# Layer 2: the FFN's inner rows quantised two steps a head over twelve heads, turned in the last three heads, and the last four bands turned two ahead

## The diff under test

VectorE runs a step of the quantisation at every second item (two a head) in heads 1 to 12, done by head 13. `turn_hidden` runs at the second item of heads 13, 14 and 15; `by_places` has no later call then, so its wait on the kept rows goes, and each turn waits for the one before to be kept. The four `down` groups run at the last item and the three drain rounds behind it. The loop on TensorE ends after the drain, and the last four bands, the last `attend` and the turning of the inverse sums stand in a written-out order, in which a band is turned before the one ahead of it is attended.

```diff
-        NORM_FROM, NORM_AT = 1, 9
-        HIDDEN_AT, DOWN_AT = [NT * h + 2 for h in (10, 11, 12)], [NT * h + 2 for h in (13, 14)] + [ITEMS - 3, ITEMS - 1]
+        NORM_FROM, NORM_AT = 1, 13
+        HIDDEN_AT, DOWN_AT = [NT * h + 1 for h in (13, 14, 15)], range(ITEMS - 1, ITEMS + 3)
...
-                    if n % NT and NORM_FROM * NT <= n < NORM_AT * NT:
+                    if n % 2 == 1 and NORM_FROM * NT <= n < NORM_AT * NT:
                         next(steps, None)
...
                     if h:
                         pe.wait_ge(*places_kept.at(h))
-                    for c, n in enumerate(HIDDEN_AT):
-                        if h == n // NT + LEAD + 1:
-                            pe.wait_ge(*hidT_kept.at(c + 1))
...
-                def turn_hidden(c, h):
-                    pe.wait_ge(*places_kept.at(h + 1))
+                def turn_hidden(c):
                     if c == 0:
+                        pe.wait_ge(*places_kept.at(HN))
                         pe.wait_ge(*hid_quantised.at(1))
+                    else:
+                        pe.wait_ge(*hidT_kept.at(c))
...
-                for n in range(ITEMS + NT * LAG + 3):
+                for n in range(ITEMS + 3):
...
                     if n in HIDDEN_AT:
-                        turn_hidden(HIDDEN_AT.index(n), n // NT + LEAD)
+                        turn_hidden(HIDDEN_AT.index(n))
                     if n in DOWN_AT:
                         down(DOWN_AT.index(n))
-                    if n == ITEMS + 3:
-                        turn_inverse()
-                    if n == ITEMS + 5:
-                        spread_inverse()
...
+                late = HN - LAG
+                turn_band(late)
+                turn_band(late + 1)
+                attend(HN - 1)
+                attend_band(late)
+                turn_inverse()
+                turn_band(late + 2)
+                attend_band(late + 1)
+                spread_inverse()
+                turn_band(late + 3)
+                attend_band(late + 2)
+                attend_band(late + 3)
```

## The computation

```python
def fp4_linear(x, w):            # blocks of 16: scale = max|x|/6, values on an 8-step grid
    return jnp.einsum('bsk,nk->bsn', fp4_quant_dequant(x), fp4_quant_dequant(w))
...
att = einsum('bhtd,bhsd->bhts', q, k) * scale + einsum('bhtd,tsd->bhts', q, embk[rel])
att = softmax(where(causal, att, -inf))
y = (einsum('bhts,bhsd->bhtd', att, v) + einsum('bhts,tsd->bhtd', att, embv[rel])) @ w_proj
...
h = silu(fp4_linear(x, w_gate)) * fp4_linear(x, w_up)      # h: 512 x 352, the inner rows
ffn = fp4_linear(h, w_down)                                # h is quantised here
```

## Where the time went without the edit

| | before |
|---|---|
| time, median of 3 (range) | 491.05 us (489.14 to 491.27) |
| the profiled execution's own time | 489.86 us |
| its span, slowest core (all cores) | 487.6 us (481.2 to 487.6) |
| granted TensorE clock, slowest core | 0.953 |
| busy: TensorE / VectorE / ScalarE | 422.8 / 322.2 / 263.3 us |
| first `by_places` of the loop (head 0) | 264.10 us |
| last exponential of the loop ends | about 347.4 us |
| first instructions of layer 3 | about 367 us |

### One profiled run, no edit

How to read it: one execution, slowest core, us unless ns; L and a number is a source line. 1 busy time by engine, 2 the same in 40 slices (tenths; PEclk the granted TensorE clock), 3 DMA queues, 4 the chain that set the end, 5 groups by cost and what they waited for, 6 DMA issues and landing times. The chain is left out here.

```text
span 487.6 us, 8584 instructions; the slowest of 8 cores (481.2 to 487.6 us)
## 1 busy us (share of the span) xinstructions
PE 422.8 (87%) x2958; PEld 300.7 (62%) x2958; DVE 322.2 (66%) x806; ACT 263.3 (54%) x663; POOL 70.4 (14%) x138
## 2 busy tenths in 40 slices
PE   2799999999999979989696868869847999999994
PEld 1466756776779557988373646547634566777543
DVE  1579898999874745787655899847424657672117
ACT  3455767686665556664234666877513622215770
POOL 2113334235222102230430000000001000000000
PEclk9999999999999989999559899999978999999998
DMA  5976000000000290000359899999576660000000
GB/s 119 249 176 172 25 22 3 22 24 22 1 23 23 51 262 12 1 0 1 70 158 234 217 247 292 238 256 230 131 215 219 200 114 1 1 1 6 1 0 23
DMA packets 66904, 49.53 MB, mean 102 GB/s; under 512 B 7271, under 2 KB 62619, under 8 KB 66715
## 3 DMA queue, kind: packets, MB, share of 16 engines
q1 hardware_dynamic: 65806, 48.19, 38.5%
q10 hardware_dynamic: 864, 0.79, 0.6%
q0 software_dynamic: 192, 0.01, 0.0%
HBM read 30.81 MB, written 18.09 MB: 100 GB/s over the span
## 5 line engine op out<-in xcount | busy, mean ns | idle before, releaser
L1766 ACT ACTIVATE c_prob<-c_pS,c_low 128x128 f32<-128x128 f32 (+1 forms) x64 | 35.0, 547 | 20.9 <-DVE c_low L1670 20.8
L2270 ACT ACTIVATE d_hid<-d_pX 128x512 f32<-128x512 f32 x32 | 18.9, 598 | 44.3 <-PE d_pX L2340 44.3
L1883 PE MATMUL c_pT<-c_ident,c_prob 128*128 128x128 f32 x160 | 29.6, 285 | 4.4 <-ACT c_probT L1773 3.6
L2340 PE MATMUL d_pX<-d_xnT,wup 128*128 128x512 f32 x64 | 31.7, 608 | 1.0 <-ACT d_hid L2270 1.0
L2351 PE MATMUL d_pX<-d_wdown,d_hid 128*128 128x128 f32 x224 | 29.6, 279 | 0.0
L1026 PE MATMUL a_pG<-a_projected,a_wg 128*128 128x512 f32 x48 | 26.0, 623 | 3.5 <-DVE a_act_in L532 3.5
L2351 PEld LDWEIGHTS d_pX<-d_wdown,d_hid 128*128 128x128 f32 x224 | 27.0, 192 | 1.9 <-issue 1.0
L2289 ACT ACTIVATE d_probT<-d_pX 128x512 f32<-128x512 f32 (+1 forms) x48 | 20.9, 569 | 8.4 <-PE d_pX L2384 5.0
L757 ACT ACTIVATE a_prob<-a_pS,a_low 128x128 f32<-128x128 f32 (+3 forms) x32 | 16.9, 527 | 15.5 <-DVE a_low L544 15.5
L1033 PE MATMUL a_pU<-a_projected,a_wu 128*128 128x512 f32 x48 | 24.7, 597 | 0.1
L2193 DVE TENSOR_REDUCE d_low<-d_pY 128x1 f32<-128x256 f32 (+3 forms) x42 | 19.6, 486 | 7.6 <-PE d_pY L2328 7.5
(11 more groups left out here) (450 smaller groups left out, 1130.0 us busy)
## 6 DMA issues: line engine op xcount, KB each, us to landing
band_dram<-c_prob SPq DMA_DIRECT2D x32, 192.0 KB, 3.5
c_rel<-rel_dram SPq DMA_DIRECT2D x26, 192.0 KB, 4.6
rel_dram<-c_by_place SPq DMA_DIRECT2D x16, 256.0 KB, 3.8
c_band<-band_dram SPq DMA_DIRECT2D x16, 256.0 KB, 4.9
x_all<-x SPq DMA_DIRECT2D x8, 256.0 KB, 6.0
rel_dram<-a_beside SPq DMA_DIRECT2D x8, 256.0 KB, 4.2
ln_rows<-a_ln SPq DMA_DIRECT2D x8, 256.0 KB, 2.4
wup<-L_upT SPq DMA_DIRECT2D x8, 256.0 KB, 6.5
```

Of the source, the lines that this page charges most:

```text
L1766: act.activation(prob[:, h % 3, at_prob(n):at_prob(n) + k_of(n)], pS[:, n % SB, 0:k_of(n)], ACT.Exp, bias=low[:, n:n + 1], scale=-1.0, acc ...
L1883: last = pe.transpose(pT[:, bank_of["item", n], u * P:(u + 1) * P], prob[:, n // NT % 3, at_prob(n) + u * P:at_prob(n) + (u + 1) * P], ide ...
L2270: act.activation(hid[:, e % 2, c, :], up_bank(n), ACT.Gelu).then_inc(hid_made.sem, 1)
L2340: pe.matmul(up_bank(n), wup[:, e, c * P:(c + 1) * P], xnT[:, :], start=True, stop=True).then_inc(up_ready.sem, 1)
```

## Forecast, written ahead of the run

No single engine was taken to bound all of layer 2's heads. VectorE and TensorE alone allowed 8 us, a DMA bound about 4.3; 5 us was taken, giving 486 us, between 481 and 490.5.

## On the chip

The edit saved 1.0% of the run time.

| | before | after |
|---|---|---|
| time, median of 4 each (range) | 490.10 us (487.83 to 491.27) | 485.31 us (483.41 to 487.08) |
| ratio, 95% interval | | 0.9897 (0.9856 to 0.9938) |
| the profiled execution's own time | 489.86 us | 486.79 us |
| its span, slowest core (all cores) | 487.6 us (481.2 to 487.6) | 484.6 us (473.1 to 484.6) |

The change made the kernel 1.0% faster, some 5 us. Ratios compare only executions that no die slowed at a lower granted clock, each experiment with the kernel before run beside it, which took 489.8 to 493.2 us there (491.4 to 492.8 us beside the early copy). The last row is VectorE's idle time put down to reads of `rel`.

The account below looks back on a forecast made before the run.

Parts of the forecast that it names:

- Both waits go: Layer 2, heads 10 and 11: TensorE's two 2.10 us waits of `by_places` on `pA` vanish, 4.2 us.
- The spread of 24 steps: Layer 2, heads 1 to 12: one VectorE step fewer in each of eight heads saves up to 4 us.
- DMA takes the rest back: Layer 2's loop, 264.2 to 346.0 us: at 253 GB/s a DMA bound leaves about 4.3 us to gain.
- The reordered bands bring little: End of layer 2: little gain, since the last band waits for its DMA anyway, 2.56 us.
- the late `down` products cost up to 1 us: `down` products moved behind layer 2's last scores: may cost up to 1 us there.

Follow-up runs that it names:

- the early copy: The kernel before with ScalarE's copy of the turned rows out of `pA` moved one item earlier; 488.37 us, ratio 0.9914 (0.9850 to 0.9978).

## Looking back

### Why the prediction was right, and where its reasons were not

The prediction was 486 us, 5 us less than before; the kernel took 485.31 us, 0.9897 of the time before, also 5 us less. **The main cause is the wait on one PSUM bank.** In heads 10 and 11 TensorE stood idle for 2.10 us each, because `by_places` could not write `pA` before ScalarE had copied the turned inner rows out of it, and that copy stood behind the head's last exponential. With that copy alone moved one item earlier, and nothing else changed, the kernel took 0.9914 of the time before (0.9850 to 0.9978), and heads 9 to 12 went from 22.7 us in the mean to 18.5 on every core. With the turns late and the quantisation left at three steps a head it took 0.9887 (0.9833 to 0.9940), as much as the whole change wins. In heads 9 to 12 the parts are plain: the wait gone, 22.7 to 18.5 us; the turns' own work moved out of them, to 17.7; the steps of the quantisation moved into them, back to 19.7.

- *Both waits go, 4.2 us.* Right, and on some cores too small: before, three cores of eight needed 23.6 us for heads 9 to 12 and five needed 22.1, and on the three the granted clock of TensorE had fallen around the end of one of the two waits, the first on two cores, the second on one.
- *The spread of 24 steps over heads 1 to 12 uses VectorE's slack, up to 4 us in the first eight heads.* The size holds only with less DMA load: with half of the band's round trip left out, heads 1 to 8 took 39.5 us with two steps a head and 44.3 with three, 4.8 us less (3.2 of them in heads 3 to 8, where the cores agree best); with the full load the kernel before and after differ by 1.7 us (0.5 in heads 3 to 8). And it forgot the price: heads 9 to 12 take 17.7 us without steps and 19.7 with them. With the late turns in both, heads 1 to 12 take 61.8 us with the spread and 62.0 with three steps a head: the spread as built is worth nothing measurable.
- *DMA takes the rest back.* Right in kind and near in size: where VectorE and TensorE alone were said to allow 8 us, the two kernels with half of the band left out differ by 7.9 us, and the whole ones by 5. With half of it left out the changed kernel's heads 3 to 8 went from 31.8 to 28.6 us, the kernel before's from 32.3 to 31.8. The reason given failed. 253 GB/s was read as the most that DMA can move; after the change windows of the loop show 269 to 277 GB/s, and 299 with the turns late and three steps a head. The limit shows not as a fixed rate but as single waits: the reads of `rel` come late for the first item of a head, 6.0 us a core in the mean against 0.8 before. Whether their number of bytes or their latency in the queue makes them late was not tried apart.
- *The reordered bands bring little; the late `down` products cost up to 1 us.* Both terms were too small and nearly cancel. With the bands put back in their old order in the changed kernel, the stretch from the last exponential to layer 3 took 19.2 us, against 17.3 before and 16.9 after: the `down` products cost 1.9 us (2.3 without the one core that waited for its last band) and the order gives 2.3. That wait of 2.56 us of the last band on its DMA, on which the prediction rested, was true of the slowest core alone: that core needed 20.3 us for the stretch, the seven others 16.7 to 17.1. After the change three cores wait 1.2 to 1.4 us for the last band.

So the total came out right by the removed wait, which was read correctly. That the sum came out at 5 us is partly luck: the spread was to win up to 4 us and DMA to take some back, the late `down` products were to cost up to 1 us, and in the measurement the spread and the new tail each cancelled against costs that the prediction had wrong or left out.

### What to carry to other kernels

When a bank is shared by two uses, look at what stands ahead of the copy that empties it in its engine's order: here one copy behind a late exponential cost two waits of 2.10 us, and moving that line alone won about 4 us. Spreading an engine's work over more rounds pays only if the rounds that receive it have slack and the ones it leaves are not then held by something else; count both ends (here, with the late turns in both kernels, 44.3 - 42.1 = 2.2 us won and 19.7 - 17.7 = 2.0 us paid). A row of the slowest core tells that core's story: look at the other seven before a term rests on it.

### What was not expected of the hardware

An idle time of 2.10 us was followed by a slower TensorE on some cores, and there it cost more than itself. Windows of 1.5 us on core 0 of the kernel before: busy times of PE, PEld, DVE, ACT, POOL, then granted clock, DMA share, GB/s.

```profile
322.00:323.50 1.50, 0.00 (x0) 0.00 (x0) 0.18 (x2) 1.28 (x4) 0.00 (x0) 1.00 0.96 213
323.50:325.00 1.50, 1.22 (x11) 0.92 (x15) 0.36 (x2) 1.22 (x4) 0.00 (x0) 0.54 1.00 221
325.00:326.50 1.50, 1.50 (x20) 1.14 (x16) 0.00 (x0) 0.63 (x3) 0.00 (x0) 0.50 0.73 204
326.50:328.00 1.50, 1.50 (x13) 1.29 (x12) 0.81 (x4) 0.36 (x1) 0.00 (x0) 0.82 0.97 224
```

TensorE did nothing in the first window, and behind it the granted clock stood at 0.50, that is 1.2 instead of 2.4 GHz, before it rose again. The same wait on core 2 left the clock at 1.00. The cores on which it fell (0, 5 and 7) needed 23.6 us for heads 9 to 12, the others 22.1: 1.5 us more. With half of the band left out in the kernel before it fell in this way on five cores; in the kernels without the wait heads 9 to 12 never lay above 20.3 us. In the changed kernel VectorE waited 3.05 us on `rel` on core 5; TensorE stood idle for 2.59 us, until 0.9 us after that wait, and its clock stood at 0.50 from 283.0 to 289.9 us. That core's heads 1 to 8 took 44.7 us where the mean of the cores is 42.1, and it was the slowest core. Four more cores of that execution show such a fall in heads 3 to 8; with half of the band left out no core does, and the kernel before shows none there. So late reads may cost through the clock as well as by the wait itself; the two were not told apart.
